# The inputs of the next batch and all FFN slices moved into the tail of attention, in a one-core decoder layer

**Trace summary.** One profiled execution on the slowest core, in us unless ns is written; L12 is line 12 of the kernel. 1 busy time (PEld: TensorE's weight loads), 2 busy tenths in 40 slices (PEclk: granted clock), 3 DMA queues, 4 the chain that ended last, 5 costly groups with the idle time before them and its releaser, 6 DMA issues.

```text
span 927.8 us, 11026 instructions
## 1 busy us (share of the span) xinstructions
PE 549.6 (59%) x3816; PEld 247.8 (27%) x3816; DVE 627.0 (68%) x1195; ACT 392.5 (42%) x792; POOL 290.1 (31%) x468
## 2 busy tenths in 40 slices
PE   0624653215856557674857557854766556952987
PEld 0202222111313233331313233321323222421433
DVE  6775775696958655797958754796967764696114
ACT  3226762212458652502458651412448661421320
POOL 0122231422433212433433312534242232524222
PEclk9855565557975568977975557977885567975999
DMA  5525863575338660105329660105229671003001
GB/s 193 147 57 90 139 112 60 116 127 108 69 60 152 114 103 12 46 23 130 64 55 155 119 105 11 46 23 131 54 45 158 114 115 23 0 12 79 1 0 46
DMA packets 223352, 74.54 MB, mean 80 GB/s; under 512 B 212544, under 2 KB 213952, under 8 KB 223296
## 3 DMA queue, kind: packets, MB, share of 16 engines
q1 hardware_dynamic: 218512, 65.32, 37.4%
q0 software_dynamic: 2480, 4.33, 2.5%
q10 hardware_dynamic: 2304, 4.20, 1.2%
HBM read 21.51 MB, written 4.19 MB: 28 GB/s over the span
## 4 chain that ended last, share of the span: by engine, by line
DVE 44%; PE 23%; DMA 11%; issue 8%; ACT 7%; POOL 6%; SPq 0%; DVEq 0%; POOLq 0%; ACTq 0%
PE score_bank L788 10%; DVE neg_max L918 8%; PE y_bank L742 6%; DMA arena<-arena 5%; ACT wide L537 4%; DMA weightT<-wide 3%; DVE wide L901 3%; DVE raw_max L891 3%; DVE rows L1032 3%; PE score_bank L673 2%; DVE wide L1040 2%; PE score_bank L801 2%; DVE rows L1034 2%; POOL arena L394 2%; DMA x2T<-arena 2%
## 5 line engine op out<-in xcount | busy, mean ns | idle before, releaser
L537 ACT ACTIVATE wide<-score_bank,exp_bias,sc 128x512 f16<-128x512 f32 x256 | 195.7, 782 | 78.2 <-POOL exp_bias L370 76.2
L918 DVE TENSOR_REDUCE neg_max<-score_bank 128x1 f32<-128x512 f32 x256 | 161.6, 679 | 28.0 <-PE score_bank L684 27.0
L370 POOL TENSOR_SCALAR exp_bias<-neg_max,sc 128x1 f32<-128x1 f32 x256 | 68.6, 268 | 187.2 <-DVE neg_max L918 174.9
L700 PE MATMUL y_bank<-v_pair,weightT 128*128 128x32 f16 x2048 | 75.2, 187 | 62.1 <-DMA weightT<-wide 44.1
L684 PE MATMUL score_bank<-kT,qT 64*128 64x512 f16 x256 | 82.8, 544 | 43.4 <-ACT wide L537 36.0
L788 PE MATMUL score_bank<-x2T,gT 128*128 128x512 f16 x352 | 93.4, 413 | 22.7 <-issue 22.7
L801 PE MATMUL score_bank<-dT,hT 128*128 128x512 f16 x352 | 87.6, 415 | 31.3 <-DVE o_tile L1133 21.7
L742 PE MATMUL y_bank<-ternT,arena 128*128 128x512 f16 x128 | 56.3, 620 | 70.3 <-DMA arena<-arena 70.3
L673 PE MATMUL score_bank<-ternT,rows 128*128 128x512 f16 x192 | 61.2, 476 | 61.5 <-DVE wide L901 28.5
L788 PE MATMUL score_bank<-x2T,uT 128*128 128x512 f16 x352 | 89.8, 402 | 11.5 <-DVE o_tile L1124 11.4
L700 PEld LDWEIGHTS y_bank<-v_pair,weightT 128*128 128x128 f16 x2048 | 63.8, 103 | 109.8 <-DMA weightT<-wide 75.2
(11 more groups left out here) (122 smaller groups left out, 845.5 us busy)
## 6 DMA issues: line engine op xcount, KB each, us to landing
x_in<-x SPq DMA_DIRECT2D x4, 1024.0 KB, 5.4
arena<-wT SPq DMA_DIRECT2D x4, 1024.0 KB, 8.9
vT<-ctxT SPq DMA_DIRECT2D x4, 1024.0 KB, 6.1
out<-o_tile ACTq DMA_DIRECT2D x16, 256.0 KB, 2.0
weightT<-wide SPq DMA_TRANSPOSE x128, 3.3
gT<-gateT POOLq DMA_DIRECT2D x1, 1408.0 KB, 13.1
uT<-upT POOLq DMA_DIRECT2D x1, 1408.0 KB, 18.7
dT<-downT POOLq DMA_DIRECT2D x1, 1408.0 KB, 25.0
```

The source lines that it names most:

```text
L370: g.tensor_scalar(exp_bias[:, p % 4, half:half + 1], neg_max[:, p % 4, half:half + 1], sc[:, at:at + 1], LOG_GRID, ALU.mult, ALU.add).then ...
L537: a.activation(w_int[:, g % RING, half * T:(half + 1) * T], score_bank[:, 2 * (p % DEEP) + half, :], ACT.Exp, bias=exp_bias[:, p % 4, half ...
L700: last = te.matmul(y_bank[:, t % 2, head * HD:(head + 1) * HD], weightT[:, g % WRING, half * NT + c, :], v_pair[:, c, head, part, :], star ...
L918: v.tensor_reduce(neg_max[:, p % 4, half:half + 1], score_bank[:, 2 * (p % DEEP) + half, :], AX.X, ALU.max, negate=True).then_inc(max_done, 1)
```

**Timings so far.**

- time, median of 3 runs (lowest to highest): 933.25 us (929.31 to 934.45)
- the profiled execution: own time, span: 929.62 us, 927.8 us
- busy: PE, DVE, ACT, POOL: 549.6, 627.0, 392.5, 290.1 us
- mean granted TensorE clock: 0.724 of full speed
- the chain that ended last, by engine: DVE 44%, PE 23%, DMA 11%, issue 8%, ACT 7%, POOL 6%

**Task.**

```python
# act_quant: 127 levels per row; bit_linear: ternary weights, y = x @ Wq.T
xq = act_quant(x)
q, k, v = (act_quant(heads(bit_linear(xq, W))) for W in (Wq, Wk, Wv))   # 16 heads of 32
w = act_quant(softmax(q @ k.T / sqrt(32)))
y = act_quant(bit_linear(act_quant(w @ v), Wp))
x = layernorm(x + y)
x = layernorm(x + wkv(decay, bonus, k=x, v=ctx))     # a scan over the 512 tokens
g, u = (x @ gate_w.T) * gate_s, (x @ up_w.T) * up_s  # 512 -> 1408
x = layernorm(x + ((silu(g) * u) @ down_w.T) * down_s)
```

**Modification.** The inputs of batch b+1 no longer form a stage between the scans of batch b and its attention. Their x is loaded at the start of attention b into a part of the arena that is free then; their maxima, the maximum over all partitions and the first two roundings stand among the last pairs of attention b. The four tiles of products and rescalings, and all 11 FFN slices of batch b-1, stand in a new function `between(b)` beside the tail of b, on every engine. The down products stay beside the scans, and no slice runs in the stage of the scans. The transposes of x1 wait for all of x1 and go by column block instead of by tile. To make room, the ring of transposed weights has 6 places instead of 7, x2 has two copies, and x is loaded a second time as the residual, into `x1_rows`. The inputs of batch 0 run before the loop. The diff, cut to its core (first the tables, then SyncE, GpSimd, ScalarE, TensorE, VectorE):

```diff
 RING = 4
-WRING = 7
+WRING = 6
 DEEP = 3
 QMAX = 127.0
...
 Q, K, V = 0, 1, 2
-INPUT_SLICES = NT + 2
+BETWEEN_SLICES = NI
 
 
...
 
-        x_in = sb("x_in", [P, NT, C])
         x1_rows = sb("x1_rows", [P, NT, C])
-        x2_rows = sb("x2_rows", [P, NT, C])
+        x2_rows = sb("x2_rows", [P, 2, NT, C])
...
         arena = sb("arena", [P, 12, C])
+        x_next = arena[:, 0:NT, :]
         stage = arena[:, :, :].rearrange("p (s k) c -> p s (k c)", s=3)
         ident32 = sb("ident32", [P, P])
...
         kv_step = sb("kv_step", [P, 2 * H])
-        wide = sb("wide", [P, 6, C])
-        grid = wide[:, 0:3, :].bitcast(F16).rearrange("p w c -> p (w c)").rearrange("p (s c) -> p s c", s=2)
+        wide = sb("wide", [P, 7, C])
+        grid = wide[:, 4:7, :].bitcast(F16).rearrange("p w c -> p (w c)").rearrange("p (s c) -> p s c", s=2)
         w_int = wide[:, 0:4, :].bitcast(F16)
...
-            for b in range(B):
-                if b:
-                    turn_x(b, 1)
-                turn_x(b, 2)
-                turn_qk(b, 0)
-                turn_x(b, 3)
-                for t in range(1, NT):
-                    turn_qk(b, t)
...
+            def attention(b):
+                if b + 1 < B:
+                    if b:
+                        sp.wait_ge(wkv_chunk_ready, b * NC)
+                    else:
+                        sp.wait_ge(weight_ternary, NW)
+                    sp.dma_start(x_next, xd[:, (b + 1) * NT:(b + 2) * NT, :]).then_inc(x_loaded, 16)
                 for p in range(PB):
                     turn_weights(b, p)
                     for t in range(2):
                         if since(t, p) == 15:
                             turn_y(b, t)
+                    if b + 1 < B and p in (28, 31):
+                        turn_x(b + 1, (p - 28) // 3)
+
+            def between(b):
+                n = b + 1
                 turn_y(b, 2)
+                if n < B:
+                    turn_x(n, 2)
+                    turn_q(n, 0)
+                    turn_k(n, 0)
                 turn_y(b, 3)
-                if b + 1 < B:
-                    sp.wait_ge(x1_ready, (b + 1) * NT)
-                    sp.dma_start(x_in[:], xd[:, (b + 1) * NT:(b + 2) * NT, :]).then_inc(x_loaded, 16)
+                if n < B:
+                    turn_x(n, 3)
+                    for t in range(1, NT):
+                        turn_q(n, t)
+                        turn_k(n, t)
+
+            def wkv(b):
+                n = b + 1
+                if n < B:
+                    sp.wait_ge(wkvT_done, n * NT)
+                    sp.dma_start(vT[:], cd[:, n * NC:(n + 1) * NC, :]).then_inc(ctx_loaded, 16)
                 turn_x2(b, 0)
-                if b + 1 < B:
-                    turn_x(b + 1, 0)
-                for t in range(1, NT):
-                    turn_x2(b, t)
...
+                turn_x2(b, 1)
+                if n < B:
+                    sp.wait_ge(x2_summed, n * NT)
+                    sp.dma_start(x1_rows[:], xd[:, n * NT:(n + 1) * NT, :]).then_inc(residual_loaded, 16)
+                turn_x2(b, 2)
+                turn_x2(b, 3)
+
...
                     for t in range(2):
                         project(b, t, since(t, p))
                     if p == 27:
-                        root(0, b * 2 * NT, 0)
+                        first_root(b, 0)
+                    if p == 22 and b + 1 < B:
+                        reduce_gx(b + 1)
+
+            def between(b):
                 project(b, 2, 15)
-                ffn_slice(b - 1, INPUT_SLICES)
-                root(0, b * 2 * NT + 1, 1)
+                kv_low(b + 1, 0)
                 project(b, 3, 15)
-                ffn_slice(b - 1, INPUT_SLICES + 1)
-                root(0, b * 2 * NT + 2, 0)
-                ffn_slice(b - 1, INPUT_SLICES + 2)
-                ffn_slice(b - 1, INPUT_SLICES + 3)
-                root(0, b * 2 * NT + 3, 1)
-                ffn_slice(b - 1, INPUT_SLICES + 4)
+                ffn_slice(b - 1, 0)
+                first_root(b, 1)
+                kv_low(b + 1, 1)
+                ffn_slice(b - 1, 1)
+                first_root(b, 2)
+                kv_low(b + 1, 2)
+                ffn_slice(b - 1, 2)
+                ffn_slice(b - 1, 3)
+                first_root(b, 3)
+                ffn_slice(b - 1, 4)
+                kv_low(b + 1, 3)
+                for k in range(5, BETWEEN_SLICES):
+                    ffn_slice(b - 1, k)
 
             def project(b, t, step):
                 if step == 15:
...
                         project(b, t, since(t, p))
+                    if p in (25, 28):
+                        round_x(b + 1, (p - 25) // 3)
+
+            def between(b):
+                n = b + 1
                 project(b, 2, 15)
-                silu_gate(b - 1, INPUT_SLICES)
+                round_x(n, 2)
+                split_qkv(n, 0)
+                project(b, 3, 15)
+                silu_gate(b - 1, 0)
                 project(b, 2, 20)
-                hidden_high(b - 1, INPUT_SLICES)
-                project(b, 3, 15)
-                silu_gate(b - 1, INPUT_SLICES + 1)
-                hidden_high(b - 1, INPUT_SLICES + 1)
-                silu_gate(b - 1, INPUT_SLICES + 2)
-                hidden_high(b - 1, INPUT_SLICES + 2)
+                hidden_high(b - 1, 0)
+                round_x(n, 3)
+                silu_gate(b - 1, 1)
+                split_qkv(n, 1)
+                hidden_high(b - 1, 1)
+                silu_gate(b - 1, 2)
+                split_qkv(n, 2)
+                hidden_high(b - 1, 2)
+                silu_gate(b - 1, 3)
                 project(b, 3, 20)
-                silu_gate(b - 1, INPUT_SLICES + 3)
-                hidden_high(b - 1, INPUT_SLICES + 3)
-                silu_gate(b - 1, INPUT_SLICES + 4)
-                hidden_high(b - 1, INPUT_SLICES + 4)
+                hidden_high(b - 1, 3)
+                silu_gate(b - 1, 4)
+                hidden_high(b - 1, 4)
+                split_qkv(n, 3)
+                for k in range(5, BETWEEN_SLICES):
+                    silu_gate(b - 1, k)
+                    hidden_high(b - 1, k)
...
 
-            def attention_inputs(b):
-                if b == 0:
-                    pe.wait_ge(weight_ternary, 3)
-                    for w in (Q, K, V):
-                        last = project_x(b, 0, w)
-                    last.then_inc(qkv_done, 1)
...
-                        total_weight(NW - 1)
+            def inputs(b, t):
+                if b == B:
+                    return
+                if t == 0:
+                    order = (Q, K, V)
+                else:
+                    order = (V, Q, K) if t % 2 else (Q, K, V)
+                for i, w in enumerate(order):
+                    if t and i == 1:
+                        pe.wait_ge(scaled_done, b * NT + t)
+                    last = project_x(b, t, w)
+                last.then_inc(qkv_done, 1)
...
                 for i in range(2):
                     pe.wait_ge(qT_in[i], landed((b + 1) * NT - 2 + i))
                     pe.wait_ge(kT_in[i], landed((b + 1) * NT - 2 + i))
-                pe.wait_ge(scaled_done, (b + 1) * NT)
                 if b == 0:
+                    pe.wait_ge(scaled_done, NT)
                     pe.wait_ge(weight_ternary, NW)
                 else:
-                    pe.wait_ge(silu_done, (b - 1) * NI + INPUT_SLICES)
-                    pe.wait_ge(hidden_ready, (b - 1) * NI + INPUT_SLICES)
+                    pe.wait_ge(e_ready, b * NC)
+                    pe.wait_ge(down_read, (b - 1) * NT)
                 for p in range(PB + LAGS[-1]):
                     if p < PB:
                         score(b, p)
                     for t in range(NT):
                         if 0 <= p - LAGS[t] - t * PT < PT:
                             weigh(b, p - LAGS[t])
+                    if p == PB + 2:
+                        pe.wait_ge(exp_done, 2 * (b + 1) * PB)
+                        inputs(b + 1, 0)
                     for t in range(3):
                         project(b, t, since(t, p))
-                pe.wait_ge(exp_done, 2 * (b + 1) * PB)
-                ffn_slice(b - 1, INPUT_SLICES)
-                ffn_slice(b - 1, INPUT_SLICES + 1)
+
+            def between(b):
+                n = b + 1
+                ffn_slice(b - 1, 0)
+                inputs(n, 1)
+                ffn_slice(b - 1, 1)
                 project(b, 3, 18)
-                turn_x1(b, 0)
-                ffn_slice(b - 1, INPUT_SLICES + 2)
-                turn_x1(b, 1)
-                ffn_slice(b - 1, INPUT_SLICES + 3)
-                turn_x1(b, 2)
-                ffn_slice(b - 1, INPUT_SLICES + 4)
-                turn_x1(b, 3)
+                inputs(n, 2)
+                ffn_slice(b - 1, 2)
+                ffn_slice(b - 1, 3)
+                inputs(n, 3)
+                for k in range(4, BETWEEN_SLICES):
+                    ffn_slice(b - 1, k)
+                pe.wait_ge(x1_ready, n * NT)
...
```

(202 more changed lines are left out.)

80 lines of the change are left out of this document (48 added, 32 removed).

**Predicted.** PE was to bound the merged middle tails and DVE batch 0's stretch. Middle batches -32, batch 0 -29, last tail +23 and pairs +24 summed to -14 us: 919 us, range 895 to 946.

**Outcome.** Run time went up by 1.3%.

The changed kernel takes 944.55 us (942.63 to 948.34, 4 runs) beside 932.27 us of the kernel before (4 runs): the ratio is 1.0132, with a 95% interval of 1.0099 to 1.0165, so it is 12 us slower.

A forecast was written before the change was run, and what follows sets the result against it.

The forecast's parts named there:

- the middle tails: Two middle batches: inputs and tail merged, bound by PE, take 74 us for 90, 16 us saved twice.
- The added work in the pairs: Pairs of three batches: added maxima, scales and maximum over all partitions, partly absorbed, lose 8 us each, 24 us.
- Batch 0: Batch 0's tail, without slices, and the inputs behind it become a DVE-bound stretch of about 54 us: 29 us saved.
- the last tail: Last batch's tail of 40 us, no inputs to hide, takes six more slices: 23 us lost.
- The strongest way to the other side: Tails: in-order queues stall, PE's clock stays low, 16 us more in each of three, 967 us; chance of slower 0.27.

**Why the prediction was wrong.**

The prediction was 919 us with a range of 895 to 946; measured were 944.55 us, 12 us slower where 14 us faster was forecast. The time lies inside the range, on the side that was held less likely. That it is inside is luck: the sum was too hopeful by 18 us for the head pairs of attention, by 13 for the middle tails and by 12 for the scans, and the rest came out 17 us better than it had it.

**The main cause of the measured outcome is the maximum over all partitions, moved on GpSimd from the stage of inputs into the middle of the head pairs.** Every one of the three holds GpSimd for 13.6 to 14.2 us (in batch 1 6.10 us idle, 0.38 of work, 7.11 idle), and the exponentials, which need a bias from GpSimd for every half pair, stop for 12.8 to 13.4 us. With the three left out, the changed kernel took 912.48 us, 32 us less. With the three taken but awaited by nobody it took 943.18 us, so it is the occupied engine that costs, not a late answer. At their old place the same three cost 15.8 us (930.75 to 914.93), about three times the 5.02 us of VectorE's wait and the 0.38 of the operation, which lay on the chain. Behind the operation GpSimd had nothing to do for 8.59 us in any case, until ScalarE released it, as its timeline in the kernel before shows; the change of its configuration behind the operation (at 435.4 us) lies inside that wait:

```profile
435.09 0.38 POOL L350 PARTITION_ALL_REDUCE gx_all<-gx  x1 [5.88 <-issue]
444.06 1.16 POOL L362 TENSOR_TENSOR k_pair<-arena,k_pair 128x512 f16<-128x512 f32 x1 [8.59 <-ACT v_pair L509]
```

**The second cause is the order of VectorE and GpSimd beside the scans, which the change altered too.** VectorE read the first two down products later than before; the later down products need the places that it frees, and the transposes of the scan's result stand behind them in TensorE's queue. With the old order put back and nothing else changed the kernel took 928.59 us, 16 us less than the changed one and 0.3% below the kernel before. With both causes undone it took 896.47 us. The two engines' orders were put back together; that VectorE's is the one that counts is read from the traces and not tested alone.

The terms of the sum, one by one:

- **The added work in the pairs, put at 8 us in each of three batches: the step that failed.** It was 12.4, 16.3 and 13.5 us, 42 us for 24. The prediction saw that the maximum holds GpSimd and that the biases queue behind it, but the only size that it had for it was 5.02 us, the wait that the old chain showed, and it called part of the loss absorbed. That wait ends with the answer; the 6.8 to 7.3 us that pass afterwards before GpSimd runs its next ordinary instruction lay off the chain. Little was absorbed: ScalarE stopped for some 13 us, and with the maximum left out the pairs were 11.0, 11.1 and 10.7 us shorter. The rest of the added work cost only 1.4, 5.2 and 2.8 us.
- **The stage of the scans, which the sum leaves out**, and so puts at no change without a reason: it grew by 12.4 us over the four batches, through the order of VectorE and GpSimd there, which the prediction passed over.
- **The middle tails, put at 74 us for 90, 16 us saved twice**: tail and the gap to the next pairs measure 80.8 and 80.3 us for 89.6 and 90.3, about 9 and 10 us saved. TensorE's busy time was rather less than the 68 us foreseen (63.56 and 60.81), at a granted clock of 0.87 and 0.91. The stalls were 15 and 17 us instead of 6: this is the term that was mis-sized here, and no run tests what would remove them. The timeline of PE in tail 1 of the changed kernel shows three of them, each a wait for the part of an FFN slice that ScalarE or VectorE had yet to do, and came to late in their order: in the first they were at the quantising of the last attention tile, in the other two at the rescaling of a q, k, v tile. The products right behind each stall took nearly twice as long as those in the unbroken run at the end, for the granted clock was 0.50, 0.50 and 0.57 behind the three stalls and 1.00 in that run (the second block, for the first stall and that run: the stretch, its length, busy times of PE, its weight loads, DVE, ACT and POOL, then the clock):

```profile
352.79 3.59 PE L850 MATMUL score_bank<-x2T,gT 128*128 128x512 f16 x8 [4.42 <-ACT o_tile L678]
...
372.19 3.60 PE L850 MATMUL score_bank<-x2T,uT 128*128 128x512 f16 x8 [3.85 <-DVE o_tile L1218]
...
392.51 3.25 PE L850 MATMUL score_bank<-x2T,gT 128*128 128x512 f16 x8 [5.97 <-ACT o_tile L678]
395.60 1.89 PE L850 MATMUL score_bank<-x2T,uT 128*128 128x512 f16 x8
```

```profile
352.79:356.38 3.59, 3.59 (x9) 1.33 (x10) 3.47 (x6) 1.76 (x3) 2.06 (x2) 0.50 0.46 89
397.33:409.41 12.08, 12.08 (x57) 5.49 (x56) 3.00 (x4) 4.53 (x7) 3.52 (x4) 1.00 0.00 0
```

- **Batch 0, put at 29 us saved**, saved 33.8 (30.4 + 49.5 us became 48.6 - 2.5), and **the last tail, put at 23 us more**, took 16.4 more. In both the engine that was to set the length is the busiest, VectorE for 40.98 of 48.6 us and TensorE for 48.28 of 55.5.
- **The strongest way to the other side, queues that stall each other and a clock that stays low in the tails, 967 us**, came in part: the stalls came, and the clock was low behind them, but over the tails with slices it was 0.87 to 0.91. The middle tails lie 7 and 6 us above the forecast, not 16, and the last tail below it. The kernel came out slower chiefly in another way, through what follows an operation that the prediction had priced up to its answer.

So the merge itself is sound: with the maximum taken for one batch only in either kernel, and the old order beside the scans, it saves 18 us (914.93 to 896.47). It was outweighed by two things that moved with it.

**What to carry to other kernels.**

Where the next link of the chain of waits is on another engine, as here, the chain prices an operation only up to its answer; before moving one, read on its own engine's timeline how long that engine stays away on both sides, and put it where nobody needs the engine afterwards. When consumers on one engine are reordered, look up which in-order queue elsewhere stands behind what they free: a product that is read a few us later can hold an unrelated one. Where a change moves several things, leaving the suspect out of both kernels tells what it costs at each place, and what the rest is worth.

**What the runs showed of the hardware.**

The maximum over all partitions is 0.38 us of work, but GpSimd idled for 6.1 to 7.0 us before it and for 6.8 to 7.3 us before its next ordinary instruction, with two changes of its configuration on either side: the operation started 5.7 to 6.6 us after the ones ahead of it, and the next instruction 6.8 to 7.3 us after the others. The Trainium skill (GPSIMD Engine Reference, 2.1 Instruction dispatch) says that the first call to a freshly loaded kernel (a routine of GpSimd, not the program) pays some 6 us for loading code, with no instruction of its own in the profile. The 5.7 to 6.6 us ahead of the operation agree with it; that a like time passes again behind it, and at each of the three uses, was the surprise here. What the engine does in either time no run here shows. In the eight products right behind a stall of 3.9 to 6.0 us inside a tail TensorE's granted clock was 0.50, 0.50 and 0.57 (0.50 is the lower of its two levels, 1.2 GHz), and they took 3.59, 3.60 and 3.25 us, for 1.89 us at 1.00.
